# A drain behind each group of matmuls in the expert pairs, in a recurrent layer with a mixture of experts

**Trace summary.** How to read it: one execution, slowest core, us unless ns; L and a number is a source line. 1 busy time by engine, 2 the same in 40 slices (tenths; PEclk the granted TensorE clock), 3 DMA queues, 4 the chain that set the end, 5 groups by cost and what they waited for, 6 DMA issues and landing times.

```text
span 516.7 us, 8558 instructions
## 1 busy us (share of the span) xinstructions
PE 314.1 (61%) x2531; PEld 229.0 (44%) x2531; DVE 309.8 (60%) x977; ACT 184.4 (36%) x390; POOL 264.9 (51%) x278
## 2 busy tenths in 40 slices
PE   0464668768636575748896962886767775544110
PEld 0352444536435464536784840654544554433000
DVE  4889877586715553544743722777767674548545
ACT  1841667435412333322553621423432332322000
POOL 2005367766575656565400065666565543457774
PEclk9997697887896888877897985799898886867555
DMA  7997499425583657677599997999999998556554
GB/s 241 338 322 256 133 368 301 165 95 193 152 202 111 192 157 197 175 180 185 152 253 228 196 242 156 234 266 217 281 280 314 227 226 241 164 157 210 163 156 128
DMA packets 145117, 109.19 MB, mean 211 GB/s; under 512 B 84529, under 2 KB 134450, under 8 KB 145074
## 3 DMA queue, kind: packets, MB, share of 16 engines
q1 hardware_dynamic: 131104, 74.48, 57.2%
q0 software_dynamic: 12288, 33.57, 22.4%
q10 hardware_dynamic: 1682, 0.59, 0.4%
HBM read 37.03 MB, written 52.69 MB: 174 GB/s over the span
## 4 chain that ended last, share of the span: by engine, by line
PE 14%; issue 11%; another core or an unknown queue 7%; DVE 6%; POOL 5%; DMA 5%; ACT 2%; SPq 2%; POOLq 0%; DVEq 0%; ACTq 0%
PE bank L855 8%; POOL xn_parts L646 5%; PE bank L877 3%; DMA w_stage<-x_slots 2%; DVE xn_parts L1573 1%; PE bank L864 1%; SPq L482 1%; DMA x_ring<-h_states 1%; DMA x_ring<-in_x 1%; DVE xn_f L1529 1%; DVE xn_f L1523 1%; PE bank L953 1%; DMA x_slots<-xn_parts,slot_u 1%; ACT xn_f L1850 1%
## 5 line engine op out<-in xcount | busy, mean ns | idle before, releaser
L646 POOL DMA_INDIRECT xn_parts<-y_slots,slot_u x128 | 129.0, 1008 | 128.9 <-issue 80.6
L627 POOL DMA_INDIRECT x_slots<-xn_parts,slot_u x128 | 129.4, 1011 | 115.7 <-DVE slot_u L1252 35.2
L855 PE MATMUL bank<-w_all,w_stage 128*128 (+1 forms) x864 | 128.6, 304 | 25.7 <-issue 18.1
L855 PEld LDWEIGHTS bank<-w_all,w_stage 128*128 128x128 f16 x864 | 90.7, 109 | 52.9 <-issue 32.4
L1523 DVE SCALAR_TENSOR_TENSOR xn_f<-bank,xn_f 128x256 f32<-128x256 f32 x72 | 30.7, 426 | 91.2 <-ACT xn_f L1850 65.3
L1850 ACT ACTIVATE xn_f<-bank 128x256 f32<-128x256 f32 x72 | 27.4, 381 | 121.4 <-remote 64.5
L1864 ACT ACTIVATE y_ring<-bank 128x512 f32<-128x512 f32 x72 | 42.9, 596 | 65.9 <-remote 38.5
L864 PE MATMUL bank<-ident_h,xn_f 128*128 128x128 f16 x288 | 31.5, 238 | 37.9 <-DVE xn_f L1529 19.8
L864 PEld LDWEIGHTS bank<-ident_h,xn_f 128*128 128x128 f16 x288 | 23.7, 112 | 46.1 <-DVE xn_f L1529 24.3
L1573 DVE SCALAR_TENSOR_TENSOR xn_parts<-xn_parts,topk_w 128x256 f32<-128x256 f32 x90 | 38.7, 478 | 5.3 <-DMA xn_parts<-y_slots,slot_u 5.0
L877 PE MATMUL bank<-w_all,sh_silu 128*128 (+1 forms) x216 | 36.7, 312 | 5.8 <-issue 5.8
(11 more groups left out here) (215 smaller groups left out, 471.9 us busy)
## 6 DMA issues: line engine op xcount, KB each, us to landing
y_slots<-y_ring SPq DMA_DIRECT2D x72, 256.0 KB
x_slots<-zero_h SPq DMA_DIRECT2D x10, 1024.0 KB
x_ring<-in_x SPq DMA_DIRECT2D x32, 256.0 KB
w_stage<-in_w13t SPq DMA_DIRECT2D x17, 256.0 KB
x_ring<-in_x SPq DMA_DIRECT2D x8, 512.0 KB, 6.7
out<-mix_sb SPq DMA_DIRECT2D x15, 256.0 KB
w_stage<-in_w2t SPq DMA_DIRECT2D x17, 128.0 KB
x_slots<-zero_h SPq DMA_DIRECT2D x1, 2048.0 KB, 14.4
```

The source lines that it names most:

```text
L627: eng.indirect_dma_start(out=x_slots, out_offset=bass.IndirectOffsetOnAxis(ap=slot_u[:, n * TOPK + k:n * TOPK + k + 1], axis=0), in_=xn_pa ...
L646: eng.indirect_dma_start(out=fin_y[:, r, j, k, :], out_offset=None, in_=y_slots[0:2 * READY_PAIR[c] * P, :], in_offset=bass.IndirectOffset ...
L855: mm = eng.matmul(gu[:, j * 2 * F:(j + 1) * 2 * F], x_blk[:, xb_at(n), px, k, j * P:(j + 1) * P], weights_of(b, pw * WH + k * 2 * F, pw * ...
```

**Old kernel.**

- median of 3 runs: 512.6 us (511.61 to 514.48)
- profiled execution: 518.51 us, span 516.7 us
- mean granted clock of TensorE: 0.814
- TensorE matmuls busy: 314.1 us (61%), 2531
- VectorE busy: 309.8 us (60%)
- ScalarE busy: 184.4 us (36%)
- GpSimd busy: 264.9 us (51%)
- DMA: 109.19 MB, mean 211 GB/s

**Reference program.**

```python
_, H = lax.scan(lambda h, u_t: (tanh(h @ A.T + u_t),) * 2, h0, u)    # 2048 steps
s = (H @ Wo.T + bo) * sigmoid(xn @ Wg.T + bg) + xn
scores = sigmoid(xt @ gate_w.T); _, idx = top_k(scores + gate_b, 4)
w = 2.5 * scores[idx] / sum(scores[idx])
for e in range(16):
    h = silu_and_mul(xt @ w13[e].T)          # 256 -> 128
    y += comb[:, e, None] * (h @ w2[e].T)    # 128 -> 256
y += silu_and_mul(xt @ w13_s.T) @ w2_s.T
out = x + s * silu(y)
```

**Modification.** In the groups of the pairs, the scan and the two products beside them, the semaphore that tells of a finished group is no longer raised by the group's last matmul. TensorE runs a drain behind the group, and the drain raises it. That makes 72 drains each in `pair_up`, `pair_h` and `pair_y_down`, 16 each in `out_mix` and `shared_down`, and one for each scan step and shift.

```diff
 def pair_up(n):
-                mm.then_inc(pair_gu, 1)
+                eng.drain().then_inc(pair_gu, 1)
 def pair_h(n):
-                    t = eng.transpose(HT[n % UP_BANKS][:, q * P:(q + 1) * P], h_parts[...],
+                    eng.transpose(HT[n % UP_BANKS][:, q * P:(q + 1) * P], h_parts[...],
                                       ident_h[:, :])
-                t.then_inc(pair_ht, 1)
+                eng.drain().then_inc(pair_ht, 1)
 def pair_y_down(n):
-                mm.then_inc(pair_down, 1)
+                eng.drain().then_inc(pair_down, 1)
 def scan_step(p, i):      # and scan_shift in the same way
-                eng.matmul(scan_cols(j), rec_bd[:, :], h, start=True, stop=True).then_inc(scan_mm, 1)
+                eng.matmul(scan_cols(j), rec_bd[:, :], h, start=True, stop=True)
+                eng.drain().then_inc(scan_mm, 1)
 def out_mix(c):
-                mm.then_inc(mix_mm, 1)
+                eng.drain().then_inc(mix_mm, 1)
 def shared_down(c):
-                mm.then_inc(sh_down, 1)
+                eng.drain().then_inc(sh_down, 1)
```

More of the change, by code:

```diff
@@ L863, in pair_h @@
                 for q in range(4):
-                    t = eng.transpose(HT[n % UP_BANKS][:, q * P:(q + 1) * P], h_parts[:, n % INNER_RING, q // 2, q % 2, :],
+                    eng.transpose(HT[n % UP_BANKS][:, q * P:(q + 1) * P], h_parts[:, n % INNER_RING, q // 2, q % 2, :],
                                       ident_h[:, :])
-                t.then_inc(pair_ht, 1)
+                eng.drain().then_inc(pair_ht, 1)
             def pair_y_down(n):
@@ L907, in scan_shift @@
                 eng.wait_ge(tanh_done, WARM + p * L)
-                eng.matmul(SCAN[:, 0:1], shift_f[:, :], H[p][:, C - 1:C, L - 1], start=True, stop=True).then_inc(scan_mm, 1)
+                eng.matmul(SCAN[:, 0:1], shift_f[:, :], H[p][:, C - 1:C, L - 1], start=True, stop=True)
+                eng.drain().then_inc(scan_mm, 1)
             def scan_check():
```

**Predicted.** TensorE's pairs were taken to lead from 251 to 300 us and partly to 460, scatters before and gathers after; 11 and 6 us make 17, 512.6 + 17 about 529.6, predicted 529 us, 518 to 542 holding it 8 times in 10.

**Effect.** New time over old: 1.122, so slower.

The changed kernel takes 578.7 us and the kernel before 514.8 us, medians of 10 runs each; the ratio is 1.122, with a 95% interval of 1.115 to 1.128. That is 64 us slower. The ratios and their intervals leave out executions over 1.5% above the fastest of the same kernel, which the medians keep. The profiled execution of the changed kernel has a span of 575.6 us, 59 us more than before.

What follows compares the result with a forecast made beforehand.

Steps and rivals of the forecast that it cites:

- the price of a group: Each drained group on TensorE was estimated to lose 0.25 us, from 0.17 of tail and 0.08 of weight load and drain.
- 0.17 us of overlap: At each group's end on TensorE, some 0.17 us hides behind the next group; a drain takes that away.
- the second term: Per drained group, 0.08 us for the drain and the next group's first weight load, which no longer hides.
- Before 251 us the scatters lead, I count nothing there: Before 251 us scatters and block loads lead, TensorE is busy 21 to 30 of 40 us; no loss counted, scan included.
- From 251 to 300 us: Some 13 pairs and 4 output products lead there: 43 groups, about 11 us, passed on as GpSimd waits for them.
- From 300 us on: To 460 us forty pairs share the path with VectorE, ScalarE and transfers; TensorE leads for about 25 groups, some 6 us.
- The tail: Behind the last pair the gathers lead, 1008 ns each, and drains cost nothing.
- The rival: Transfers, over their full share from 260 to 300 us and 340 to 420, hide the delay: 513 us; within 0.5%: 0.07.

**Why the prediction was wrong.**

**The direction and the mechanism held; the price of a group and the number of groups that count were too small.** The prediction said that a drain takes away the overlap of a group's end with the next group, 17 us in all, 529 us. Measured were 64 us more, 578.7 us, outside the range of 518 to 542. By stages it added 0 us before 251 us, 11 from there to 300 us, 6 from 300 to 460 us and 0 behind the last pair. The profiled executions show 18.9, 15.5, 25.6 and -1.1 us, 59 in all.

**The main cause** is that TensorE takes up nothing of the next group of matmuls until the group ahead has ended, and that this happens 275 times on an engine that then leads nearly everywhere. With all drains kept and the signals moved back to the matmuls the kernel took 581.6 us, 1.120 times the kernel before where the change has 1.122, so the other engines' later start is not it. With no drain but a wait of TensorE for its own signal behind each group, the kernel took 567.6 us, 1.084 times the kernel before: about seven tenths of the loss. A steady pair (12 up matmuls, 4 transposes and 6 down matmuls, in three groups) went from 2.19 us to 2.99 with the waits, to 3.41 with a drain, and to 3.57 with two. In the changed kernel the chain of waits from 136 to 262 us is TensorE's but for two pieces, and over nine tenths of it from 300 to 500 us are TensorE's work or idle time that no other engine ended.

**The price of a group was mis-sized.** The prediction took 0.25 us, from 0.17 us of overlap and 0.08 us for weight load and drain. Measured are 0.41 us ((3.41 - 2.19) / 3), and 0.34 to 0.46 over the steady pairs. The 0.17 us of overlap is there in the trace before and gone in the one after; the second term should have been about 0.24 us. A wait of TensorE for its own signal costs 0.27 us, close to the whole 0.25; a drain costs 0.14 us more than that, for which the prediction had left almost nothing. How much of it is weight loads that come later and how much matmuls that no longer overlap wasn't separated: both went together in every run. The Trainium skill, in "TensorE: Matmul & The Clock Gate", Step-by-step: what each phase is for, says that the drain of one matmul overlaps the fill of the next and that weight loads are pulled ahead of matmuls still under way. The trace of the kernel before agrees: down matmuls start 0.17 us before the transposes ahead of them end, and weight loads follow each other without idle time. The traces of the drained kernels show both gone.

**"Before 251 us the scatters lead, I count nothing there" was wrong.** The delay was 18.9 us at pair 15, and with drains in pairs 0 to 15 and the scan alone the kernel lost 22 us. The chain of waits of the kernel before begins with a scatter at 247.8 us and holds nothing earlier, so it couldn't say what led until then; the prediction took TensorE's 21 to 30 busy us of 40 for time to spare. The scatters themselves waited 27.7 us for results of the pairs, and 52.1 us in the changed kernel. Nor did the prediction ask how much work a drained pair would be at the clock of that stage, or whether this clock would hold: it went from 0.83 to 0.64 on average from 140 to 260 us (to 0.54 with the early drains alone), and a matmul was busy for 0.19 us in place of 0.13 (87.0 us by 460, 78.7 by 619). TensorE's waits for ScalarE in the scan, 18.8 us there before, were gone. With the scatters freed of their waits for the pairs, the early drains still cost 21 us, so those waits are not the path that the loss needs. How much of the early loss is the clock's was not settled: with drains behind the 27 scan steps and shifts alone the kernel lost 12 us at a clock of 0.77, and with drains behind the 48 groups of pairs 0 to 15 alone 8 us at 0.73. The Trainium skill, in "TensorE: Matmul & The Clock Gate", A second HAM failure mode: psum-queue depth-cycling, says that short, frequent idle times between groups of matmuls can make the clock swing between its levels. The early stage of the changed kernel looks so, with stretches of 10 us at 0.50 to 0.87, but from 270 to 330 us, with like gaps behind every group, the granted clock stayed at 1.00; the gaps alone don't lower it.

**From 251 to 300 us: 11 us forecast, 15.5 measured.** The sum was near, but not by its terms. The prediction had 11 us for 13 pairs and 4 output products; 18 pairs went by between the results of pairs 15 and 33. The delay grew by 12.8 us from pair 15 to 27, at about 1.1 us for each of 12 pairs where the prediction's price gives 0.75, and 4.8 us were taken up again at pair 28; at pair 33 it stood at 34.4 us. A price and a number of pairs that were too small are set off in part by slack that the prediction didn't see, which is luck.

**From 300 us on: 6 us forecast, 25.6 measured.** The prediction spoke of forty pairs between 300 and 460 us, where 32 results came, and counted the groups, some 25, that the chain of the kernel before puts on TensorE. But a chain shows who leads now, and with each pair 1.2 us longer TensorE comes to lead also where VectorE, ScalarE or a transfer had. Its two longest waits for VectorE from 300 us on, 34 us together, came down to 6 us, and short idle times of its own took their place. 38 pairs at 1.22 us would be 46 us; 25.6 us reached the end, and the rest fell into slack. With drains in pairs 16 to 71 and the two products alone the kernel lost 42 us, where the prediction had all its 17, at a mean granted clock as high as before (0.819 and 0.814).

**The tail held.** Behind the last pair the prediction counted nothing, and 48.8 us became 47.7.

**The rival fell.** It said that transfers, at a share of 1.11 from 260 to 300 us, would hide the delay. The share fell to 0.70 there while the delay grew. The likely reading is that the transfers were busy because the pairs were fast, and gave way as these slowed.

**What to carry to other kernels.**

A drain behind a group of matmuls, or a wait of TensorE for its own last matmul, costs the overlap of that group with the next: here 0.41 us and 0.27 us a group, while in the kernel before, with the signal on the last matmul, the weight loads of the next group follow without idle time. Let the last matmul raise the semaphore, and let only the consumer wait. When you price many small stops, don't count only those on the present chain: add them to the engine's work in each stage and compare with that stage's length, and do it at the lower of the granted clocks if the stage has shown it.

**What the runs showed of the hardware.**

- A drain behind a group costs 0.41 us, 0.14 us more than a wait of TensorE for the group's own signal (pairs of 3.41 us against 2.99), while a second drain, right behind the first, adds about 0.07 us.
- With drains behind the early groups the mean granted clock from 140 to 260 us was 0.54, and 0.83 without them. TensorE was then busy for 90.8 of the 120 us in place of 78.7, with 438 matmuls in place of 619, as each took longer.
- Gaps of 0.36 us and more ahead of every group's weight loads went with a granted clock of 1.00 from 270 to 330 us in the changed kernel, so such gaps alone don't lower it.
- Whether the drain or the matmul raises the semaphore made no difference that could be measured (1.120 and 1.122).
